# A six-layer block: exponentials of two PSUM banks at once, max tiles in alternate array halves, output bank emptied one exponential earlier

### What is the reference?

```python
q, k, v = (proj(x).reshape(b, s, 16, 8).transpose(0, 2, 1, 3) for proj in (Q, K, V))
scores = jnp.einsum('bhqd,bhkd->bhqk', q, k) / math.sqrt(8)     # 16 heads, 2048 x 2048
attn = jax.nn.softmax(scores, axis=-1)
out = jnp.einsum('bhqk,bhkd->bhqd', attn, v)
```

### What does the change do?

A `scores` step makes two score tiles (heads j and j+1, one in each half of the array) behind one wait, and one ScalarE instruction takes the exponential of both banks. Semaphore counts go by pairs. The order of max tiles within a unit is drawn from two lists, one for each array half, so that they alternate; "sum" follows "dif" four tiles later instead of six. In a period the steps are regrouped. The copy of bank 7 is put ahead of the third exponential instruction of the next unit (before the fifth score tile; it stood behind the sixth). The turn of the maxima is one tile earlier in the ring.

```diff
+PAIR = 2
+PAIR_STEPS = STEPS // PAIR
-TURN_AFTER = 3
+TURN_AFTER = 2
...
-        PLAIN = [(j, tile, block) for tile in range(TC) for block in range(2) for j in range(SPLIT_HEADS)]
-        PLAIN += [(j, tile, block) for tile in range(TC) for block in range(NC) for j in range(SPLIT_HEADS, GH)]
+        PLAIN = [[(r, tile, block) for tile in range(TC) for block in range(2)]
+                 + [(r + 2, tile, block) for tile in range(TC) for block in range(NC)] for r in range(2)]
...
-                shape = ("dif", "plain", "plain", "plain", "plain", "plain", "sum", "plain")
+                shape = ("dif", 1, 0, 1, "sum", 0, 1, 0)
+            for j, tile in SPLIT:
                 for kind in shape:
+                    order.append((kind, j, tile, 2) if kind in ("dif", "sum") else ("plain",) + next(plain[(kind + j) % 2]))
...
-                shape = ["values", "tile", "tile", "score", "tile", "score", "turn", "score"] + ["tile"] * late
-                shape += ["score", "out", "tile", "tile", "values", "score", "tile", "score"] + ["tile"] * late
-                shape += ["tile", "tile", "score", "score", "out"]
+                turn = ["turn"] * (r == PERIODS - 2)
+                shape = ["values", "tile", "tile", "scores"] + turn + ["tile", "scores"] + ["tile"] * late
+                shape += ["out", "tile", "tile", "values", "tile", "scores", "tile"] + ["tile"] * late
+                shape += ["scores", "tile", "out"]
...
-            def scores(n, i):
+            def scores(n, pair):
...
-                if n * STEPS + i >= SCORE_BANKS:
-                    pe.wait_ge(s["exp_done"], n * STEPS + i - SCORE_BANKS + 1)
+                if n * PAIR_STEPS + pair >= SCORE_BANKS // PAIR:
+                    pe.wait_ge(s["exp_done"], n * PAIR_STEPS + pair - SCORE_BANKS // PAIR + 1)
+                for r in range(PAIR):
+                    i = pair * PAIR + r
+                    kt, j = i // GH, i % GH
+                    at_k, at_q = k_cols(n, j) + kt * P, q_cols(n, j)
+                    mm = nc.tensor.matmul(bank(i % SCORE_BANKS), KS[rows_of(j, KFULL), at_k:at_k + P],
+                                          QS[rows_of(j, KFULL), at_q:at_q + BANK], start=True, stop=True)
+                mm.then_inc(s["score_ready"], 1)
...
-                nc.scalar.activation(probs[:, slot * BANK:(slot + 1) * BANK], bank(i % SCORE_BANKS), ACT.Exp,
+                nc.scalar.activation(probs[:, slot * BANK:(slot + PAIR) * BANK], bank(first % SCORE_BANKS, PAIR), ACT.Exp,
                                      scale=SCALE).then_inc(s["exp_done"], 1)
...
-                    if what == "score":
+                    if what == "scores":
+                        if at == GH // PAIR and n > 0:
+                            keep_outputs(n - 1)
                         weights(u, at)
-                        if at == GH + 1 and n > 0:
-                            keep_outputs(n - 1)
```

More of the change, by code:

```diff
@@ L920, in macaron @@
                   + [(Q_SIDE, c) for c in range(1, NC)])
-        PLAIN = [(j, tile, block) for tile in range(TC) for block in range(2) for j in range(SPLIT_HEADS)]
-        PLAIN += [(j, tile, block) for tile in range(TC) for block in range(NC) for j in range(SPLIT_HEADS, GH)]
+        PLAIN = [[(r, tile, block) for tile in range(TC) for block in range(2)]
+                 + [(r + 2, tile, block) for tile in range(TC) for block in range(NC)] for r in range(2)]
         SPLIT = [(j, tile) for tile in range(TC) for j in range(SPLIT_HEADS)]
         def tile_order(u):
-            plain, split = iter(PLAIN), iter(SPLIT)
+            plain = [iter(PLAIN[r]) for r in range(2)]
             if u == 0:
-                order = [("plain",) + next(plain) for _ in range(2 * ABS_TILES)]
-                shape = ("dif", "plain", "plain", "plain", "plain", "sum")
+                order = [("plain",) + next(plain[i % 2]) for i in range(2 * ABS_TILES)]
+                shape = ("dif", 1, 0, 1, 0, "sum")
             else:
                 order = []
-                shape = ("dif", "plain", "plain", "plain", "plain", "plain", "sum", "plain")
-            for j, tile in split:
+                shape = ("dif", 1, 0, 1, "sum", 0, 1, 0)
+            for j, tile in SPLIT:
                 for kind in shape:
-                    order.append(("plain",) + next(plain) if kind == "plain" else (kind, j, tile, 2))
+                    order.append((kind, j, tile, 2) if kind in ("dif", "sum") else ("plain",) + next(plain[(kind + j) % 2]))
             return order
@@ L977, in unit_order @@
                 late = n == 0 and r < (AHEAD - FIRST_AHEAD) // 2
-                shape = ["values", "tile", "tile", "score", "tile", "score", "turn", "score"] + ["tile"] * late
-                shape += ["score", "out", "tile", "tile", "values", "score", "tile", "score"] + ["tile"] * late
-                shape += ["tile", "tile", "score", "score", "out"]
+                turn = ["turn"] * (r == PERIODS - 2)
+                shape = ["values", "tile", "tile", "scores"] + turn + ["tile", "scores"] + ["tile"] * late
+                shape += ["out", "tile", "tile", "values", "tile", "scores", "tile"] + ["tile"] * late
+                shape += ["scores", "tile", "out"]
                 kt = 2 * r - 2
-                i = 2 * r * GH
+                pair = r * 2 * GH // PAIR
                 for what in shape:
@@ L989, in unit_order @@
                         kt += 1
-                    elif what == "score":
-                        order.append(("score", n, i))
-                        i += 1
+                    elif what == "scores":
+                        order.append(("scores", n, pair))
+                        pair += 1
                     elif what == "tile" and n < UNITS - 1:
@@ L996, in unit_order @@
                             order.append(step)
-                    elif what == "turn" and r == PERIODS - 2 and n < UNITS - 1:
+                    elif what == "turn" and n < UNITS - 1:
                         order.append(("turn", n + 1, 0))
                     elif what == "out" and n == UNITS - 1:
-                        order.append(("out", n, i // GH - 1))
+                        order.append(("out", n, pair * PAIR // GH - 1))
             return order
@@ L1136, in softmax_tensor @@
                 mm.then_inc(s["v_raw"], 1)
-            def scores(n, i):
-                kt, j = i // GH, i % GH
-                if i == 0:
+            def scores(n, pair):
+                if pair == 0:
                     pe.wait_ge(s["shift_in"], (n + 1) * 32)
-                if n * STEPS + i >= SCORE_BANKS:
-                    pe.wait_ge(s["exp_done"], n * STEPS + i - SCORE_BANKS + 1)
[L1145 to L1148, removed]
+                if n * PAIR_STEPS + pair >= SCORE_BANKS // PAIR:
[7 more added lines that the diff above has]
+                mm.then_inc(s["score_ready"], 1)
             def values(n, kt):
-                pe.wait_ge(s["exp_done"], n * STEPS + GH * (kt + 1))
+                pe.wait_ge(s["exp_done"], n * PAIR_STEPS + GH // PAIR * (kt + 1))
                 if kt == 0:
@@ L1303, in size_out, with weights @@
                 nc.scalar.activation(SIZE[nth % 2], max_bank(u, at), ACT.Abs).then_inc(s["abs_done"], 1)
[L1305 to L1308, removed]
+            def weights(n, pair):
+                first = pair * PAIR
+                kt = first // GH
+                act.wait_ge(s["score_ready"], n * PAIR_STEPS + (pair + 1))
+                if first % GH == 0 and not (n == 0 and kt < RING // GH):
                     act.wait_ge(s["pv_done"], n * KEY_TILES + (kt - RING // GH + 1))
-                slot = i % RING
-                nc.scalar.activation(probs[:, slot * BANK:(slot + 1) * BANK], bank(i % SCORE_BANKS), ACT.Exp,
+                slot = first % RING
+                nc.scalar.activation(probs[:, slot * BANK:(slot + PAIR) * BANK], bank(first % SCORE_BANKS, PAIR), ACT.Exp,
                                      scale=SCALE).then_inc(s["exp_done"], 1)
@@ L1327, in softmax_scalar @@
                 for what, u, at in unit_order(n):
-                    if what == "score":
+                    if what == "scores":
+                        if at == GH // PAIR and n > 0:
+                            keep_outputs(n - 1)
                         weights(u, at)
-                        if at == GH + 1 and n > 0:
-                            keep_outputs(n - 1)
-                        kt = at // GH
-                        if n == UNITS - 1 and at % GH == GH - 1 and kt % OUT_STEPS == 0 and kt > 0:
+                        kt = at * PAIR // GH
+                        if n == UNITS - 1 and at % (GH // PAIR) == GH // PAIR - 1 and kt % OUT_STEPS == 0 and kt > 0:
                             heads_out(kt // OUT_STEPS - 1)
@@ L1436, in softmax_gpsimd @@
                     g = u // NC + 1
-                    pool.wait_ge(s["score_ready"], u * STEPS)
+                    pool.wait_ge(s["score_ready"], u * PAIR_STEPS)
```

### What does the profiler show before the change?

The page is one execution under the profiler, slowest core; times in us unless marked ns, Lnnn a source line. Parts: engine busy times, 40 slices in busy tenths (PEclk is TensorE's granted clock), DMA queues, the critical chain, the costliest instruction groups (busy, mean ns, idle before and its releaser), DMA issues.

```text
span 1118.6 us, 18235 instructions
## 1 busy us (share of the span) xinstructions
PE 951.7 (85%) x5737; PEld 485.4 (43%) x5738; DVE 782.7 (70%) x1815; ACT 770.1 (69%) x1564; POOL 269.5 (24%) x435
## 2 busy tenths in 40 slices
PE   7788736944969999999999999999999999984592
PEld 4365325922433344444344444444444444343492
DVE  5776723652957898888888898888888888223263
ACT  4554423732126899999999899899899899862271
POOL 3700943423970000009000018000000000002442
PEclk9999967978558999999999999999999999995797
DMA  8700192228750000008000006000000000001123
GB/s 249 94 1 1 28 110 57 60 60 243 113 68 1 2 1 2 1 2 88 2 2 1 2 14 76 2 2 1 2 2 1 2 2 1 2 1 36 53 66 92
DMA packets 58176, 43.04 MB, mean 38 GB/s; under 512 B 17776, under 2 KB 50416, under 8 KB 57584
## 3 DMA queue, kind: packets, MB, share of 16 engines
q0 software_dynamic: 28512, 19.87, 12.5%
q1 hardware_dynamic: 29584, 22.17, 8.0%
HBM read 22.14 MB, written 14.72 MB: 33 GB/s over the span
## 4 chain that ended last, share of the span: by engine, by line
PE 76%; DVE 7%; POOL 7%; DMA 4%; issue 3%; ACT 2%; SPq 0%; DVEq 0%; ACTq 0%; POOLq 0%
PE psum L1158 22%; PE psum L1146 15%; PE psum L1063 13%; PE psum L1067 5%; PE psum L357 4%; PE psum L698 4%; PE psum L709 4%; POOL qk_rows L1397 3%; POOL sorted_in L869 3%; PE psum L282 2%; DMA q_rows<-osb 1%; DVE maxima L1211 1%; PE psum L309 1%; PE psum L295 1%; DVE stats L235 1%
## 5 line engine op out<-in xcount | busy, mean ns | idle before, releaser
L1311 ACT ACTIVATE probs<-psum 128x512 f32<-128x512 f32 x1024 | 530.7, 606 | 65.9 <-PE psum L1146 65.8
L1211 DVE TENSOR_REDUCE maxima<-psum 128x1 f32<-128x512 f32 x768 | 494.0, 685 | 112.1 <-PE psum L1063 90.5
L1063 PE MATMUL psum<-qk_rows 64*128 64x512 f32 x768 | 292.2, 478 | 16.5 <-DMA qk_rows<-k_rows 13.4
L1146 PE MATMUL psum<-qk_rows 64*128 64x512 f32 x1024 | 278.6, 432 | 9.6 <-DMA qk_rows<-shift_parts 9.6
L1158 PE MATMUL psum<-probs,VCUR 128*9 128x512 f32 x2048 | 269.2, 598 | 15.7 <-ACT osb L1294 15.7
L1146 PEld LDWEIGHTS psum<-qk_rows 64*128 64x128 f32 x1024 | 145.3, 186 | 142.2 <-ACT probs L1311 117.9
L1063 PEld LDWEIGHTS psum<-qk_rows 64*128 64x128 f32 x768 | 142.6, 193 | 83.0 <-DVE maxima L1211 36.1
L1411 POOL DMA_DIRECT2D qk_rows<-shift_parts x32 | 17.9, 574 | 540.9 <-DVE shift_parts L1234 540.9
L1303 ACT ACTIVATE XN<-psum 128x512 f32<-128x512 f32 x128 | 76.6, 598 | 63.0 <-PE psum L1067 59.4
L1067 PE MATMUL psum<-mid_rows,qk_rows 64*128 64x512 f32 x256 | 119.8, 474 | 0.0
L282 PE MATMUL psum<-ones 128*128 128x512 bf16 x69 | 29.8, 613 | 86.8 <-DMA sorted_in<-arena,dest 49.9
(11 more groups left out here) (179 smaller groups left out, 821.1 us busy)
## 6 DMA issues: line engine op xcount, KB each, us to landing
qk_rows<-q_rows POOLq DMA_DIRECT2D x128, 32.0 KB, 2.7
qk_rows<-k_rows POOLq DMA_DIRECT2D x16, 256.0 KB, 8.1
sorted_in<-osb SPq DMA_DIRECT2D x2, 1548.0 KB, 16.8
arena<-sorted_in SPq DMA_DIRECT2D x48, 64.5 KB, 1.8
W<-w SPq DMA_DIRECT2D x1, 2048.0 KB, 8.7
XT<-y_rows SPq DMA_DIRECT2D x8, 256.0 KB, 3.9
k_rows<-osb SPq DMA_DIRECT2D x4, 512.0 KB, 5.8
qk_rows<-zero_rows POOLq DMA_DIRECT2D x16, 128.0 KB, 2.9
```

The source lines that it names most:

```text
L1063: nc.tensor.matmul(max_bank(u, at), queries, KS[rows_of(j, KFULL), at_k:at_k + BANK], start=True, stop=True).then_inc(s["max_raw"], 1)
L1146: nc.tensor.matmul(bank(i % SCORE_BANKS), KS[rows_of(j, KFULL), at_k:at_k + P], QS[rows_of(j, KFULL), at_q:at_q + BANK], start=True, stop= ...
L1211: nc.vector.tensor_reduce(maxima[:, to:to + 1], max_bank(u, at), AX.X, ALU.max).then_inc(s["max_read"], 1)
L1311: nc.scalar.activation(probs[:, slot * BANK:(slot + 1) * BANK], bank(i % SCORE_BANKS), ACT.Exp, scale=SCALE).then_inc(s["exp_done"], 1)
```

### What were the times without the change?

| | before |
|---|---|
| time, median of 3 | 1116.97 us |
| profiled execution: time / span | 1120.43 / 1118.6 us |
| mean granted TensorE clock | 0.91 |
| TensorE matmul busy | 951.7 us (85%) |
| VectorE busy | 782.7 us (70%) |
| ScalarE busy | 770.1 us (69%) |
| ScalarE exponentials, line 1311 | 1024 of 128x512, 530.7 us |
| VectorE maxima, line 1211 | 768 of 128x512, 494.0 us |
| TensorE scores, line 1146 | 1024, 278.6 us |
| TensorE values, line 1158 | 2048, 269.2 us |
| ScalarE copies of bank 7, line 1294 | 16, 9.6 us |

### Faster or slower?

Change in run time: -2.9%.

| | before | after |
|---|---|---|
| time, median (4 runs each) | 1117.03 us | 1085.85 us (1083.58 to 1087.69) |
| ratio | | 0.9709, 95% interval 0.9674 to 0.9744 |
| span of the profiled execution | 1118.6 us | 1085.9 us |
| one unit, copy of bank 7 to copy, mean of 14 steps | 41.06 us | 38.94 us |
| the last unit, in which no max tiles are made | 38.19 us | 37.94 us |

The change takes about 31 us. The units are measured by the starts of the copies of bank 7, which stand one to a unit: 385.02, 959.79 and 997.98 us before (the first, the fifteenth and the last), 383.37, 928.59 and 966.53 us after. Fourteen steps gave 574.77 - 545.22 = 29.6 us, 2.11 us each, and the last one 0.25 us; the other 2.9 us of the 32.7 by which the spans differ lie ahead of the first copy and behind the last.

The account below looks back on a forecast made before the run. TensorE, ScalarE and VectorE were all near their limits: TensorE could give 5.8 us a unit, VectorE's floor allowed 5.6. Half, 2.8 us for 15 units (42 us), plus 2 us in the last gave 1073, stated as 1075; range 1054 to 1104 us.

Parts of the forecast that it names:

- The copy: At the junction of units: the early copy of bank 7 removes about 1.06 us of TensorE idleness a unit.
- How much of TensorE's room could be had: Over a unit: TensorE could give back 8 x 0.6 + 1 = 5.8 us; half, 2.8 us, was taken.
- The half: For each of 15 units: in-order engines with three max banks and two score pairs miss the floor, so 2.8 us.
- The rate itself: In a period: 0.15 us a matmul, 2.4 us for sixteen, 4.5 us with two values, against 5.1 before.
- VectorE's floor of 35.3 us a unit: VectorE's busy 86% of 40.9 us is 35.3 us a unit, a floor that stays and allows 5.6 us.
- the ring of three max banks: Within a unit: three max banks, with in-order engines and two score pairs, keep the kernel from reaching the floor.
- The wide exponential: On ScalarE: a wide exponential saves only its fixed part, taken as 0.05 us a pair, 1.6 us a unit.
- The last unit: At the kernel's end: the shape of the last unit gains about 2 us from ScalarE.
- The way to the other side: At 512 pairs: two banks freed together starve engines, 0.1 us lost each beyond the gain, near 1135 us; slower 0.12.

### Why the prediction came out right, and which term was off

The measured outcome is 31 us faster. Its main cause is the earlier copy of the output bank: with that move alone in the kernel before, the ratio was 0.9833, 18 us off, and a unit fell by 1.12 us, 15.7 us over 14 units. The second cause is the order of the max tiles: with the old order put back into the new kernel it took 1095.6 us, ratio 0.9772 against 0.9709, and a unit was 0.80 us longer, which is 11 us over 14 units by the trace and 7 us by the ratios. The exponential over two banks and its paired wait are a small third: with single exponentials and single waits in the new order the ratio was 0.9725, and a unit 0.23 us longer, some 3 us by the trace and not clear of the noise in the times. Of the 2.11 us a unit, the copy and the tile order leave 0.19, and about that much is seen at the turn of the maxima, where the longest step between two `values` (TensorE's products with V, two to a period) fell from 3.64 us to 3.48 with the old tiles. Whether the earlier turn, the regrouped steps or the pairs did this was not tried.

**The copy** was priced at 1.06 us a unit, from the idleness in front of the values. It gave 1.12 us. This idle time of TensorE was worth its full length, since nothing else was late at the junction of two units: the step there fell from 3.23 us to the ordinary 2.10.

**How much of TensorE's room could be had** was the term that was mis-sized. The prediction read 0.15 us a matmul from four scores that alternate in array halves, put 2.4 us for sixteen and 2.1 us for two values in a period, 4.5 us in all, got 0.6 us to gain in each and took about half of the total, 2.8 us a unit with the copy. The half was a guess, for which it named only the fixed order of the engines and the small number of banks. Measured are 2.11 us a unit; without the copy's 1.12 us, 0.99 us remain, 0.12 us a period where the prediction's half leaves (2.8 - 1.06) / 8 = 0.22. The total also holds the idleness at the copy twice: the 5.1 us a period are a whole unit's time by eight and contain it, and 1 us was added for it again. Counted once, the room is 4.9 us instead of 5.8. Of this the copy gave all of its 1.06 us, and the other 3.8 gave 0.99, a quarter: that both together came near a half is luck. The stated 1075 us was 11 us too low.

The rate itself was nearly right. In the new kernel the sixteen matmuls take 4.82 - 2 x 0.98 = 2.86 us, 0.18 us each, but they include waits: with ScalarE's absolute values and VectorE's plain maxima taken on half of the columns, a period took 4.55 us, close to the 4.5. VectorE's floor of 35.3 us a unit held too: 91.4% of 38.94 us are 35.6 us. (Its row of five reductions gives 0.63 us each, not 0.62; nothing hangs on it.)

The alternation works, but it had little to mend. Counted from the first tile of a period, VectorE's read of the second tile starts at 0.77 us when the two lie in one array half, and at 0.57 us with one in each half. That collision stood only in every second period of the kernel before, so about 0.20 us was to be had four times a unit, no more.

**What holds the other part back** is the ring of three max banks, which the prediction named only as a general reason to halve. A period has two steps from `values` to `values`, of 2.10 and 2.72 us. In the longer one the fourth max tile waits for the bank that ScalarE's absolute value frees, and the fifth for the bank that VectorE's maximum frees, and the values stand behind both in TensorE's order. The 2.72 us are the sum of this chain: 0.98 us of values, 0.57 from the first tile to VectorE's read, and 1.17 from the start of that read to the next values. These waits end 0.13 us apart. With ScalarE's read cut to half of its columns the step stayed 2.72 us; with VectorE's reads cut so it was 2.59 us; with both cut 2.45 us and the kernel took 1051 us. So 0.27 us a period, more than twice what the change gained inside it, lay behind waits that it left in place. The Trainium skill says in "TensorEngine Tiling (Array Packing)", section "PSUM Bottleneck", that tiling speeds up TensorE but not the emptying of PSUM, which may be the bottleneck after a fourfold speedup. The trace agrees in kind, with two array halves and not four: with 256 instead of 512 columns read, and TensorE's work unchanged, the kernel is 3% faster.

**The wide exponential** was priced at 0.05 us a pair; two wide ones take 1.94 us for 2.06, which is 0.06 a pair. The prediction left it out of the sum for the 15 units, as ScalarE had idle time. There the paired form, exponential and waits together, gave 0.23 us a unit, not 32 x 0.05 = 1.6. The last unit was to give 2 us by it. From copy to copy it gave 0.25 us, and 0.6 counted from the first values behind the copy, since the copy itself now stands earlier. ScalarE waited there for scores, 5.9 us in all (5.4 before), so less work for it had little to give.

**The way to the other side**, TensorE and both readers starving since two banks are freed at once, did not come about. Its price does not add up either: 0.1 us at each of 512 pairs on top of 1075 us makes 1126, not 1135. ScalarE does wait 0.52 us a period for scores, but in the short step, whose 2.10 us no halved read has shortened; it looks like ScalarE's spare time and no loss. With single waits that step was not shorter, but 0.05 us longer in every second period.

### What carries over to other kernels?

An idle time that one copy causes at every turn of a loop can be had for moving that copy one or two instructions forward, once its input is ready: look for it before reshaping the loop. When engines run in a fixed order with few buffers, a shorter wait is worth only its distance to the next one: list all waits in front of the instruction that closes the rhythm with the times they end, and shorten them together. And before pricing a better packing of TensorE, count how often the bad neighbours occur; here it was once in two periods, not in all.

### What did the runs show that was not expected?

Two matmuls of 64 rows in different array halves start within 0.01 us of each other behind a wait, and in one half 0.34 us apart; the reader of the second then starts 0.20 us later. Beside a busy share of TensorE of 99.6% in the new kernel, it could still be made 3% faster by halving the reads of PSUM, without touching TensorE's work: the ends of matmuls are modelled, and a matmul behind a wait shows as 0.50 us where one in a full row shows as 0.39. From 500 to 600 us the share was above 99% in all six kernels tried, whatever their time.
